# A four-layer graph network on one core: paired natural squares in the second hop and the pulls, and two column panels turned in place

**Profiler page.** How to read it: one execution, slowest core, us unless ns; L and a number is a source line. 1 busy time by engine, 2 the same in 40 slices (tenths; PEclk the granted TensorE clock), 3 DMA queues, 4 the chain that set the end, 5 groups by cost and what they waited for, 6 DMA issues and landing times.

```text
span 1041.8 us, 11917 instructions
## 1 busy us (share of the span) xinstructions
PE 927.4 (89%) x4290; PEld 457.8 (44%) x4290; DVE 485.1 (47%) x1313; ACT 261.8 (25%) x709; POOL 74.6 (7%) x88
## 2 busy tenths in 40 slices
PE   5999999998999999898788899999999999999600
PEld 4565665665665434333223353444444444334300
DVE  6786856666531535435256433342124211455545
ACT  3676655554544412211000130000000000000000
POOL 4000000000000000000000010111102200000173
PEclk9999999999999999999999999999999999999855
DMA  9999999999999999999999999999989998995012
GB/s 308 398 417 419 420 421 420 422 422 420 423 420 403 375 393 400 408 412 391 387 387 406 409 418 421 421 388 348 349 294 361 368 353 318 372 422 211 17 37 44
DMA packets 99599, 375.64 MB, mean 361 GB/s; under 512 B 19344, under 2 KB 19408, under 8 KB 71760
## 3 DMA queue, kind: packets, MB, share of 16 engines
q1 hardware_dynamic: 86352, 297.81, 73.7%
q10 hardware_dynamic: 9216, 67.11, 15.3%
q0 software_dynamic: 3968, 9.90, 2.9%
HBM read 305.59 MB, written 69.21 MB: 360 GB/s over the span
## 4 chain that ended last, share of the span: by engine, by line
PE 77%; DMA 13%; POOL 3%; DVE 3%; issue 3%; ACT 0%; SPq 0%; POOLq 0%; DVEq 0%; ACTq 0%
PE pe_far L776 28%; PE pe_near L779 18%; DMA arena<-in_adj_dram 13%; PE pe_turn L749 10%; PE pe_rows L857 4%; POOL vectors L722 3%; PE pe_more L749 3%; PE pe_far L779 2%; PE pe_far L821 2%; PE pe_more L821 2%; PE pe_turn L801 2%; PE pe_near L801 2%; PE pe_flip L850 1%; PE pe_rows L1026 1%; PE pe_turn L938 1%
## 5 line engine op out<-in xcount | busy, mean ns | idle before, releaser
L776 PE MATMUL pe_far<-arena,vectors 128*128 128x512 f32 x672 | 296.9, 595 | 0.6 <-DVE vectors L1580 0.5
L779 PE MATMUL pe_near<-arena,vectors 128*64 128x512 f32 x880 | 212.3, 608 | 7.6 <-ACT half_sums L1135 5.0
L776 PEld LDWEIGHTS pe_far<-arena,vectors 128*128 128x128 f32 x672 | 124.9, 191 | 143.3 <-issue 142.3
L1313 DVE MAX8 top<-arena 128x8 f32<-128x512 f32 x256 | 158.3, 681 | 61.7 <-DMA arena<-in_adj_dram 58.4
L1110 ACT ACTIVATE arena<-pe_turn 128x512 f32<-128x512 f32 x240 | 137.1, 595 | 138.2 <-PE pe_turn L749 137.0
L749 PE MATMUL pe_turn<-ident,arena 128*128 128x128 f32 x960 | 124.6, 281 | 16.9 <-issue 9.6
L749 PEld LDWEIGHTS pe_turn<-ident,arena 128*128 128x128 f32 x960 | 109.3, 144 | 59.0 <-issue 47.6
L779 PEld LDWEIGHTS pe_near<-arena,vectors 128*64 128x64 f32 x880 | 56.1, 137 | 111.2 <-issue 84.0
L712 POOL DMA_INDIRECT pulled_sums<-in_adj_dram,cut_no_u x32 | 30.5, 952 | 793.0 <-DVE vectors L1305 586.6
L1567 DVE TENSOR_TENSOR sums<-pe_far,sums 64x512 f32<-64x512 f32 x14 | 9.6, 683 | 150.4 <-PE pe_far L776 150.4
L833 PE MATMUL pe_turn<-arena,vectors 128*64 128x512 f32 x224 | 54.0, 603 | 14.0 <-DMA arena<-in_adj_dram 13.9
(11 more groups left out here) (180 smaller groups left out, 679.5 us busy)
## 6 DMA issues: line engine op xcount, KB each, us to landing
arena<-turned_scratch SPq DMA_DIRECT2D x153, 1024.0 KB, 10.2
arena<-in_adj_dram SPq DMA_DIRECT2D x128, 1024.0 KB, 18.3
turned_scratch<-arena ACTq DMA_DIRECT2D x64, 1024.0 KB, 8.4
vectors<-in_x_dram SPq DMA_DIRECT2D x8, 128.0 KB, 14.1
feats_scratch<-below SPq DMA_DIRECT2D x8, 128.0 KB, 3.0
out_dram<-shared SPq DMA_DIRECT2D x4, 256.0 KB, 2.6
pulled_sums<-in_adj_dram,cut_no_u POOLq DMA_INDIRECT x32, 7.9
vectors<-feats_scratch,neighbour_u POOLq DMA_INDIRECT x32, 2.4
```

What stands on the lines that cost most here:

```text
L776: ins = pe.matmul(bank[:, :], vectors[:, k * PB + b, slot:slot + 2, :].rearrange("p a f -> p (a f)"), tile, start=(first and b == 0), stop ...
L779: ins = pe.matmul(bank[side(b), :], vectors[:, k * PB + b, slot, :], tile, start=(first and b < 2), stop=(last and b >= 2))
L1313: ins = dve.max(top8[:, m, :], lying(square, m))
```

**Timings so far.**

| quantity | before |
| --- | --- |
| median of 3 runs | 1043.7 us (1041.61 to 1045.08) |
| the profiled execution's own time | 1043.66 us |
| its span in the profile | 1041.8 us |
| mean granted TensorE clock | 0.964 |
| TensorE busy | 927.4 us (89%) |
| VectorE busy | 485.1 us (47%) |
| ScalarE busy | 261.8 us (25%) |
| DMA | 375.64 MB, mean 361 GB/s |

**Computes.**

```python
for k in range(2):                                   # L0: two hops
    x = tanh(concat([adj @ x, x]) @ W[k])
deg = adj.sum(axis=0) + 1.0                          # L1: GCN, with adj transposed
dinv = rsqrt(deg); z = dinv[:, None] * (x @ W)
out = relu(dinv[:, None] * (adj.T @ z + z) + b)
terms = [x, L @ x]                                   # L2: Chebyshev, L = adj, K = 4
terms.append(2.0 * (L @ terms[-1]) - terms[-2])      # twice
out = einsum('kni,kio->no', stack(terms), weight)
scores = leaky_relu(a_self + a_neigh, 0.2) + (-1e10 * (1.0 - A))   # L3: attention, A = adj
out = relu(softmax(scores) @ feats + bias)
# after each layer: x = layernorm(x + layer(x))
```

**Modification.** The second hop and all pulls take natural squares in pairs of neighbouring columns, as two halves of 256 rows by 1,024 columns, so that each row of a transfer is 4 KB and no longer 2 KB; which squares are turned anew changes with it (still twelve), and column pulls go by pairs of panels. Rows r from 2 on of column panels 0 and 1 stay in their slots after the pull and are turned in place, twelve squares where there were seven; square (1, 0) comes from the scratch. Panel 7 of y2 comes last.

```diff
+AGAIN = {0: (2, 3), 1: (2, 3), 2: (3,), 3: (3,)}
 def is_early(i, k):
-    return i > 3 or (k - i) % 2 == 0
+    return k // 2 not in AGAIN.get(i, ())
 def is_again(i, k):
 def pulls(i):
     return [(PULL, i, c) for c in range(QUARTERS - 1, i // 2 - 1, -1)]
-def column_pulls(k):
-    return [(COLUMN, k, r) for r in range(k + 1, PANELS)]
+def column_pulls(c):
+    return [(COLUMN, c, r) for r in range(PANELS - 1, 2 * c + 1, -1)]
 def belows(k):
...
     for i in late_pulls():
         seq += pulls(i)
-    seq += column_pulls(6) + column_pulls(5) + column_pulls(4) + pulls(ROW_ORDER[HOP2][-1])
-    seq += column_pulls(3) + column_pulls(2) + column_pulls(1) + belows(6) + belows(5) + belows(4)
-    seq += column_pulls(0) + belows(3) + belows(2) + belows(1) + belows(0)
+    seq += column_pulls(2) + column_pulls(1)[:-1] + pulls(ROW_ORDER[HOP2][-1]) + column_pulls(1)[-1:]
+    seq += column_pulls(0) + belows(6) + belows(5) + belows(4) + belows(3) + belows(2) + belows(1) + belows(0)
     return seq + squares(CHEB1) + squares(CHEB2) + CHEB3_LIST
...
 def is_paired(stage, i, k):
-    return stage == HOP1 and (i > 0 or k > 1)
+    return stage == HOP1 and (i > 0 or k > 1) or stage == HOP2 and is_again(i, k)
+def is_swapped(k, r):
+    return k < 2 and r > 1
+SWAPS = [(k, r) for k in (1, 0) for r in range(2, PANELS)]
+Y2_ORDER = (6, 5, 4, 3, 2, 1, 0, 7)
 def loads_of(item):
...
     stage, i, c = item
     if is_paired(*item):
-        return [(HOP1, i, c // 2, half) for half in range(2)]
+        return halves(HOP1 if stage == HOP1 else PULL, i, c // 2)
     if stage == PULL:
-        return [(HOP2 if is_again(i, k) else PULL, i, k) for k in pair(i, c)]
+        return halves(PULL, i, c)
+    if stage == COLUMN:
+        return halves(COLUMN, c, i)
     if stage == BELOW:
-        return [(BELOW, i, r) if i else (COLUMN, i, r) for r in pair(i + 1, c)]
+        return [load for r in pair(i + 1, c)
+                for load in (halves(COLUMN, r, i // 2) if is_swapped(i, r) else [(BELOW, i, r)])]
     return [item]
+def halves(stage, i, c):
+    return [(stage, i, c, half) for half in range(2)]
 def load_times():
...
         def lying(square, m):
-            if not is_paired(*square):
+            stage, i, k = square
+            if (stage, i, k) in SLOT:
                 return slot_of(SLOT[square])[:, m, :]
-            _, i, k = square
-            start = SLOT[HOP1, i, k // 2, m // 2] * TILE + (2 * (m % 2) + k % 2) * PANEL
+            start = SLOT[PULL if stage == HOP2 else stage, i, k // 2, m // 2] * TILE + (2 * (m % 2) + k % 2) * PANEL
             return arena[:, start:start + PANEL]
         def tile_of(square):
...
                 for b in range(PB):
                     for r in held:
-                        square = (BELOW, k, r) if k else (COLUMN, k, r)
-                        have(square)
-                        if k == 0 and b == 0:
-                            pe.wait_ge(swapped_back, PB * r)
+                        if is_swapped(k, r):
+                            tile = lying((COLUMN, r, k), b)
+                            pe.wait_ge(swapped_back, PB * SWAPS.index((k, r)) + b + 1)
+                        else:
+                            have((BELOW, k, r))
+                            tile = slot_of(SLOT[BELOW, k, r])[:, b, :]
                         lone = len(held) == 1
-                        ins = pe.matmul(bank[side(b if lone else r), :], vectors[:, k * PB + b, 0, :],
-                                        slot_of(SLOT[square])[:, b, :], start=(b <= lone), stop=(b >= PB - 1 - lone))
+                        ins = pe.matmul(bank[side(b if lone else r), :], vectors[:, k * PB + b, 0, :], tile,
+                                        start=(b <= lone), stop=(b >= PB - 1 - lone))
                 ins.then_inc(multiplied, 1)
             def pull_row(i):
...
                         pe.wait_ge(far_taken, FAR_NO[CHEB1, PANELS - 2])
                         pe.wait_ge(evacuated, PB * PANELS * PANELS)
                     need(pe, sent_taken, n - 1)
-                    held = loads_of(item)
+                    for load in loads_of(item):
+                        have(load)
                     for m in range(PB):
-                        for square in held:
-                            have(square)
-                            lone = len(held) == 1
-                            ins = pe.matmul(bank[side(m if lone else square[2]), :], z[:, i * PB + m, :],
-                                            slot_of(SLOT[square])[:, m, :], start=(m <= lone), stop=(m >= PB - 1 - lone))
+                        for k in pair(0, item[2]):
+                            ins = pe.matmul(bank[side(k), :], z[:, i * PB + m, :], lying((PULL, i, k), m),
+                                            start=(m == 0), stop=(m == PB - 1))
                     ins.then_inc(pulled, 1)
-            def pull_column(k):
-                pe.wait_ge(evacuated, PB * len(TURN_LIST))
-                need(pe, column_taken, PANELS - 2 - k - 1)
-                for square in column_pulls(k):
-                    r = square[2]
-                    have(square)
+            def pull_column(items):
+                for item in items:
+                    _, c, r = item
+                    if r == PANELS - 1:
+                        pe.wait_ge(evacuated, PB * len(TURN_LIST))
+                        if c == 0:
+                            pe.wait_ge(column_taken, 1)
+                    for load in loads_of(item):
+                        have(load)
                     for m in range(PB):
-                        ins = pe.matmul(bank_of(square)[side(m), :], z[:, r * PB + m, :], slot_of(SLOT[square])[:, m, :],
-                                        start=(r == k + 1 and m < 2), stop=(r == PANELS - 1 and m >= 2))
+                        for k in pair(0, c):
+                            ins = pe.matmul(bank_of(item)[side(k), :], z[:, r * PB + m, :], lying((COLUMN, r, k), m),
+                                            start=(r == PANELS - 1 and m == 0), stop=(r == 2 * c + 2 and m == PB - 1))
                     ins.then_inc(pulled, 1)
             def next_rows(key):
...
             def pulled_rows(k):
                 next_rows(("pulled", k))
-                if k == PANELS - 1:
+                weights = wb[:, W_GCN, F * (k % 2):F * (k % 2) + F]
+                if k >= PANELS - 2:
                     pe.wait_ge(sent_taken, len(SENT))
-                    project(F, [(pulled_acc[:, k // 2, :], wb[:, W_GCN, F * (k % 2):F * (k % 2) + F])])
+                    project(F, [(pulled_acc[:, k // 2, :], weights)])
                 else:
-                    pe.wait_ge(pull_joined, PANELS - 1 - k)
-                    project(F, [(pulled_sums[:, k % CUTS, :], stack[:, S_GCN, :])])
+                    pe.wait_ge(pull_joined, QUARTERS - 1 - k // 2)
+                    project(F, [(pulled_sums[:, k // 2, :], weights)])
             def below_rows(k, swaps=()):
-                pe.wait_ge(y2_ready, PANELS - k)
+                pe.wait_ge(y2_ready, Y2_ORDER.index(k) + 1)
                 for at, item in enumerate(belows(k)):
                     multiply_below(item)
-                    for r in swaps[at:at + 1]:
-                        swap(r)
-            def swap(r):
-                n, square = r - 1, (COLUMN, 0, r)
+                    for n in swaps[at:at + 1]:
+                        swap(n)
+            def swap(n):
+                k, r = SWAPS[n]
                 for b in range(PB):
                     if n:
                         pe.wait_ge(swapped_back, PB * (n - 1) + b + 1)
                     elif b < 2:
                         pe.wait_ge(brought_taken, FIRST_BELOWS)
-                    elif b == 2:
-                        pe.wait_ge(column_taken, PANELS - 2)
-                    elif b == 3:
-                        pe.wait_ge(column_taken, PANELS - 1)
+                    else:
+                        pe.wait_ge(column_taken, QUARTERS - 1)
                     for m in range(PB):
                         ins = pe.transpose(swap_bank(b)[:, m * P:(m + 1) * P],
-                                           slot_of(SLOT[square])[:, m, b * P:(b + 1) * P], ident[:, :])
+                                           lying((COLUMN, r, k), m)[:, b * P:(b + 1) * P], ident[:, :])
                     ins.then_inc(swapped, 1)
-            pull_column(6)
-            pull_column(5)
-            pull_column(4)
+            pull_column(column_pulls(2))
+            pull_column(column_pulls(1)[:-1])
             pull_row(ROW_ORDER[HOP2][-1])
-            pulled_rows(7)
-            pull_column(3)
+            pull_column(column_pulls(1)[-1:])
             pulled_rows(6)
-            pull_column(2)
+            pull_column(column_pulls(0)[:1])
             pulled_rows(5)
-            pull_column(1)
+            pull_column(column_pulls(0)[1:3])
             pulled_rows(4)
+            pull_column(column_pulls(0)[3:5])
+            pulled_rows(3)
```

(92 more changed lines are left out.)

**Forecast.** The memory path sets the pace up to about 588 us, TensorE after that, with added waits for slot refills. 1043.7 - 13.5 + 9.5 + 22 = 1061.7 us; predicted 1062 us, range 1037 to 1077.

**Effect.** Run time went up by 4.8%.

The changed kernel took 1094.69 us (median of 4 runs, 1090.71 to 1094.89) against 1043.37 us: 4.83% slower by the means (ratio 1.0483, 95% interval from 1.0453 to 1.0513), 51 us by the medians. The span of the profiled execution grew from 1041.8 to 1092.9 us. The forecast had the direction and 18 us of the 51 us.

What follows compares the result with a forecast made beforehand.

Steps and rivals of the forecast that it cites:

- Natural loads in 4 KB runs: Up to the end of the column pulls: 64 natural squares go from 387 to about 420 GB/s, returning 13.5 us.
- Five more squares turned in place: Between the products, where TensorE is the limit: each turning takes 1.9 us of the chain, so five add 9.5 us.
- Refills of the two free slots: Products of panels 6 to 2: fifteen turned squares pass through two slots, and waits over eight refills add 22 us.
- The estimate of one load: Refills below the diagonal: 2.7 us fixed and 2.5 us for 1 MB, about 5 us per load.
- the 20 to 30 us of waiting: Products below the diagonal: waits over eight refills, only partly hidden by products and a swap; 22 us taken.
- The forecast's other outcome: Products below: loads take little over 2.5 us, refills are hidden, total near 1035 us; faster by over 0.3% given 0.14.

**Why the forecast had the direction and missed the size.**

The main cause of the 51 us is room on chip. The change keeps twelve squares in twelve of 14 slots until the last products below the diagonal, and fifteen turned squares for the products of panels 6 to 2 must pass through the two left. A load starts only when a product frees its slot and lands 4.7 to 4.9 us later (two together 7.0 us or more), and TensorE idles for much of that: from 568 to 655 us the queues were 43% busy at 159 GB/s and TensorE was busy for 58.6 us of the 87. With two more slots in an idle buffer and no other change, the kernel took 1055.9 us in place of 1094.7; with nothing held it took 1039.6 us, with eight squares held 1046.6 us. The step of the forecast that failed is the price of this: it put the refills at 22 us, and they came to about 46.5 us together with the fall of TensorE's clock, which was not in its sum.

Point by point:

- **Natural loads in 4 KB runs would return 13.5 us of TensorE's waits up to the end of the column pulls.** The place was right, the size wrong. The forecast took 420 GB/s for the new runs; they moved about 409, against 387 for 2 KB runs. One square of 1.0486 MB then takes 2.56 us in place of 2.71, for 64 squares 9.3 us. Part was lost again: from 350 to 380 us, early in the second hop, the new kernel moved 351 GB/s and the old one 376, and over the whole hop the row pulls waited 9.8 us for the addition to the diagonal blocks where they had waited 1.7. The column pulls ended 19.7 us earlier (567.8 against 587.5 us), but the old kernel had by then done six squares of the products below (1.9 us each) and two projections (1 us each) more, 13.4 us: the net gain was about 6.3 us.
- **Five more squares turned in place would cost 1.9 us each, 9.5 us.** This holds only where TensorE is the limit. With all twelve turnings left out, the stretch in which TensorE waits for loads was as long as ever (88 us against 87), and the stretch behind it lost 14 us for its six. The kernel as a whole took 15.5 us less, not twelve times 1.9, 22.8 us.
- **Refills of the two free slots would cost 22 us.** The mechanism was right, and this is the term most mis-sized. From the end of the column pulls to the last product below, the old kernel took 54.2 us, 67.6 with the 13.4 us of work that it had done earlier; the new one took 123.6 us, 56.0 more. Less 9.5 us of turnings at the forecast's price, 46.5 us are left. The estimate of one load, about 5 us, was good (4.7 measured), and so was the 20 to 30 us of waiting, of which the forecast took 22: TensorE was idle for 28.5 of the 87 us. The rest of those 56.0 us is work that kept TensorE busy for longer: 15.2 us more for the same 224 product instructions (68.3 us against 53.1), and 12.4 us more for twelve turnings against seven (28.4 against 16.0).
- **TensorE's clock was not in the sum.** While TensorE waited, its granted clock fell: 0.84 on average over those 87 us, 0.73 with the turnings out, and 1.00 with the two more slots. Products between the waits took up to 6.25 us for a pair in place of 3.66. In the chain that ended last, the pieces of product between 582 and 653 us took about 11 us more than the same pieces at full clock, a size read from their durations and not isolated by a run. So a wait for a load cost more than its own length.
- **The forecast's other outcome was 1035 us, if turnings and projections hid the refills.** They did not: a lone load takes 4.7 us, not little over 2.5, and the first refills have no turning beside them.

The terms, as an account of the time and not each isolated by a run: 6.3 us gained ahead, 9.5 for turning at the forecast's price, 46.5 for refills and clock, 1.4 behind the stretch, in sum the 51.1 us between the two spans.

The Trainium skill, "DMA: Bandwidth & Descriptors", section "Anatomy of one DMA — SWDGE (gpsimd) path", gives a fixed part of about 2.0 us beside the bytes at 436 GB/s, so an estimate of 4.4 us for 1 MB. Here, issued from SyncE, such loads took 4.7 us at the least, 0.3 us above that estimate.

The Trainium skill, "TensorE: Matmul & The Clock Gate", section "What's actually happening", says that the clock's default is throttled and that activity releases it. The traces agree: the granted clock was 1.00 where TensorE was kept fed, and 0.84 where it waited between products (0.73 with the turnings left out).

**What to carry to other kernels.**

Saving a reload by keeping a buffer on chip costs slots for as long as it is kept. Count what is free while it is held: here 2 free slots of 1 MB let the queues run at 43%, since a load took 4.7 us and its 2.5 us of transfer could overlap too few others; two more free slots brought back 39 of 51 us, and with 4 or 6 free TensorE waited 1.2 us for turned squares. A load shared by two panels, as the pairs are, is freed only when the later panel is done, which should make this sharper; no run here isolates that. Where TensorE is made to wait in short pieces, its clock is to be counted too.

**What the runs showed of the hardware.**

Natural squares in runs of 4 KB moved at 409 GB/s against 387 in runs of 2 KB (5.7% more), while the turned squares, stored contiguously, moved at about 421 GB/s with nothing held. And removing six turnings from a stretch that waits for loads lowered TensorE's clock there (0.84 to 0.73) without shortening the stretch.
